# Projections, key rotation and the second layer norm's halves: an order of work in an attention and expert layer

## The chip, the cores and the metric

One core of a Trainium2 chip runs the kernel. The metric is the device time in microseconds, the median of several executions. A changed kernel is compared with the kernel before on the same chip.

## The reference

A batch of 8 sequences of 512 tokens with 512 features goes through one transformer layer with adaptive layer norms (shortened):

```python
mod = (_silu(L0_c) @ L0_wmod).reshape(8, 6, 1, -1)     # sa, ca, ga, sb, cb, gb
ga, gb = sign * maximum(abs(.), 0.25)
x = x + ga * attn(_layernorm(x) * (1 + ca) + sa)
x = x + gb * ffn(_layernorm(x) * (1 + cb) + sb)

# attn: 16 heads, latent keys and values (128) and queries (384)
kv_c = x @ W_kvd + b_kvd
keys_c, values, keys_r = kv_c @ W_ku, kv_c @ W_vu, _apply_rope(kv_c @ W_kr)
q_c = x @ W_qd + b_qd
queries_c, queries_r = q_c @ W_qu, _apply_rope(q_c @ W_qr)
scores = (queries . keys, both parts) * scale, causal
ctx = softmax(scores) @ values ; return ctx @ W_o + b_o

# ffn: a base product and 8 low-rank experts (rank 16), the best 2 by a router
result = x @ base_w.T + base_b
gate = top 2 of softmax(x @ router_w.T + router_b), normalised
return result + 2.0 * ((x @ lora_A) * gate) @ lora_B
```

## The kernel before

Every product is made of three: numbers are split into a high and a low part, and `three()` (lines 307 to 311) multiplies high by high, high by low and low by high. Each result in PSUM is read twice: ScalarE writes its high part (`m_hi`), VectorE then the low part and frees the bank (`m_free`). Products go through a ring of four banks `mb` in one fixed order; scores and base products have four banks `sk` of their own.

The order of every engine is written out by hand, and all follow the same list of stages; `Place` counts the stages and gives each wait its number. A wait for a bank is a wait for the stage four places back in the ring.

A batch has four groups of four heads. A head goes `query` (9 matmuls), `pack` (SyncE copies rotated queries and keys into `q2` and `kk`), four `score`s, row minimum on VectorE, exponential on ScalarE, reciprocal on VectorE, `normalise` on GpSimd, four `turn`s (transposes of the probabilities) and `context`. Each head's work is interleaved with the next one's. `project(t)` (12 matmuls) multiplies a group's contexts by `wvo`, four times a group and one group late. `wvo` has a single buffer of 2 MB; `after_project` on SyncE loads the next one when `project(3)` has read it. In a batch's last group `project(0)` to `project(3)` come early, so that the last group's own can follow behind it.

`spin(n, kind, half)` makes the rotated part of keys (`KK`, 3 matmuls a half) and queries (`QQ`, 9 matmuls a half) of a group; VectorE multiplies by cosine and sine, GpSimd adds (`spin_sum`), ScalarE takes the high and GpSimd the low part (`spin_lo`), and SyncE's `pack` waits for all four low parts.

While a batch's last group runs, the next batch's first layer norm, its features (`feature(c)`: four transposes, scale and shift, high and low part of 128 features of all tokens) and its latent products (`latent(m)`) are done. Behind the last group come `project(t)` with `gated`, `residual`, `residual_stats` and `normed` for each quarter of the tokens, then the next batch's `shift`, `query`, `shiftT`, `query`, the second layer norm's features 0 to 3, the next batch's first four scores, four `expert` products (13 matmuls of 136 columns each) and four base products (13 matmuls of 512 columns each). The features wait for all four quarters normalised (line 641, `ln_xn`). While experts and base run, VectorE works out the gates.

## Time and profile before

| | us |
|---|---|
| median of three runs | 2280.82 (2278.77 to 2281.82) |
| profiled execution | 2280.99 |
| its span on the core | 2279.2 |
| TensorE matmuls busy | 2070.8 (91%) |
| VectorE busy | 1395.0 (61%) |
| ScalarE busy | 853.0 (37%) |
| GpSimd busy | 835.6 (37%) |
| mean granted TensorE clock | 0.955 of full |

In the rows, PE is TensorE, DVE VectorE, ACT ScalarE, POOL GpSimd, SPq SyncE's queue. L309 to L311 are the three products of `three()`, and the tile names tell the stage: `mb<-wvo` is a projection, `mb<-qcT,wp` a query, `sk<-kvT,qa` the first part of a score, `mb<-cst,xn` a feature's transposes, `sk<-pT,hT` a base product, `mb<-pT,kvr` a context.

### The profile page before, as it was taken

The numbers are of one execution on the slowest core, as the hardware profiler recorded it, in microseconds if no ns is written. First come the engines' busy times: TensorE is split into PE (matmuls) and PEld (weight loads), VectorE is DVE, ScalarE is ACT, GpSimd is POOL, SyncE is SP. The second block draws the span as 40 slices with busy tenths as digits, with TensorE's granted clock in tenths as the row PEclk, the third lists the DMA queues.
The fourth block names the chain that finished last, engine by engine and source line by source line (L and its number), as shares of the span: only waits on it lengthen the run. The fifth ranks groups of instructions, "written<-read, shape, count | busy, mean of one in ns | idle before, by whom it ended". The sixth has DMA issues, their size and how long they took to land.

```text
span 2279.2 us, 31352 instructions
## 1 busy us (share of the span) xinstructions
PE 2070.8 (91%) x10860; PEld 1720.1 (75%) x10860; DVE 1395.0 (61%) x4057; ACT 853.0 (37%) x2155; POOL 835.6 (37%) x909
## 2 busy tenths in 40 slices
PE   5768989899899998999898998999898998999977
PEld 2247878788778887788787887788787887778866
DVE  4335656676565665666566765656656765656643
ACT  2224433254333443244332543334432443334431
POOL 2013431454244441444333541444314542435312
PEclk8888999999999999999999999999999999999998
DMA  8956553565436553555435564465625654365531
GB/s 331 369 176 154 144 138 105 155 183 141 126 132 186 133 151 124 162 163 155 126 122 160 155 156 144 140 164 133 167 88 161 180 147 121 133 184 139 149 113 71
DMA packets 115749, 352.20 MB, mean 155 GB/s; under 512 B 14066, under 2 KB 14226, under 8 KB 113544
## 3 DMA queue, kind: packets, MB, share of 16 engines
q1 hardware_dynamic: 112440, 339.08, 51.9%
q0 software_dynamic: 3152, 11.10, 1.3%
q8 instruction: 89, 1.46, 0.3%
q14 instruction: 68, 0.56, 0.1%
HBM read 220.03 MB, written 29.43 MB: 109 GB/s over the span
## 4 chain that ended last, share of the span: by engine, by line
PE 68%; DVE 10%; DMA 7%; ACT 7%; POOL 6%; issue 2%; SPq 1%; POOLq 0%; DVEq 0%; ACTq 0%
PE mb L309 14%; PE mb L311 14%; PE mb L310 14%; PE mb L416 5%; PE sk L309 5%; PE sk L311 4%; PE sk L310 4%; DMA wvo<-wvo_d 4%; PE sk L404 3%; PE sk L405 3%; DMA acc<-in_wmod 2%; ACT pr L904 2%; DVE pT L1201 2%; POOL rr L1645 2%; POOL acc L1664 2%
## 5 line engine op out<-in xcount | busy, mean ns | idle before, releaser
L1650 POOL TENSOR_TENSOR pr<-pr,rsm 128x128 f32<-128x128 f32 (+3 forms) x512 | 371.2, 726 | 1007.4 <-DVE rsm L1195 1003.5
L904 ACT ACTIVATE pr<-sk,nb 128x128 f32<-128x128 f32 (+3 forms) x512 | 270.9, 529 | 514.3 <-DVE nb L1187 513.7
L1201 DVE TENSOR_TENSOR pT<-mb,pT 128x128 fp32r<-128x128 f32 (+3 forms) x512 | 237.4, 484 | 91.8 <-ACT pT L911 91.1
L1184 DVE CUSTOM_DVE_ANT_0 sk<-sk,cst 128x128 f32<-128x128 f32 (+3 forms) x512 | 249.2, 487 | 31.7 <-PE sk L405 31.7
L911 ACT ACTIVATE pT<-mb 128x128 fp32r<-128x128 f32 (+3 forms) x512 | 204.9, 435 | 124.1 <-PE mb L416 116.9
L309 PE MATMUL sk<-kvT,qa 128*128 128x128 f32 (+3 forms) x512 | 198.6, 388 | 47.7 <-issue 22.0
L416 PE MATMUL mb<-cst,pr 128*128 128x128 f32 x1280 | 205.3, 276 | 5.2 <-DVE cxT L1128 2.6
L1130 DVE SCALAR_TENSOR_TENSOR qa<-mb,qbias,qa 128x512 fp32r<-128x512 f32 x128 | 96.0, 750 | 146.8 <-ACT qa L866 146.8
L1645 POOL TENSOR_TENSOR rr<-rr 128x512 fp32r<-128x512 f32 x128 | 167.1, 1322 | 23.5 <-ACT rr L899 23.5
L416 PEld LDWEIGHTS mb<-cst,pr 128*128 128x128 f32 x1280 | 152.3, 141 | 29.3 <-DVE cxT L1128 4.2
L311 PE MATMUL sk<-kvT,qa 128*128 128x128 f32 (+3 forms) x512 | 170.4, 333 | 0.0
L310 PE MATMUL sk<-kvT,qa 128*128 128x128 f32 (+3 forms) x512 | 170.1, 332 | 0.0
L404 PE MATMUL sk<-kk,q 128*128 128x128 f32 (+3 forms) x512 | 169.3, 331 | 0.0
L405 PE MATMUL sk<-kk,q 128*128 128x128 f32 (+3 forms) x512 | 168.9, 330 | 0.0
L309 PE MATMUL mb<-pT,kvr 128*128 128x512 f32 (+3 forms) x512 | 159.5, 311 | 8.4 <-DVE pT L1201 8.4
L1215 DVE TENSOR_TENSOR acc<-mb,acc 128x512 f32<-128x512 f32 x128 | 88.0, 687 | 127.9 <-PE mb L311 127.6
L311 PE MATMUL mb<-pT,kvr 128*128 128x512 f32 (+3 forms) x512 | 165.3, 323 | 0.0
L310 PE MATMUL mb<-pT,kvr 128*128 128x512 f32 (+3 forms) x512 | 165.1, 322 | 0.0
L309 PE MATMUL mb<-wvo,hT 128*128 128x512 f32 x256 | 109.6, 428 | 58.3 <-DMA wvo<-wvo_d 58.3
L309 PE MATMUL mb<-qcT,wp 128*128 128x512 f32 x384 | 156.1, 406 | 3.9 <-DVE qa L1130 3.9
L311 PE MATMUL mb<-qcT,wp 128*128 128x512 f32 x384 | 152.1, 396 | 0.0
L310 PE MATMUL mb<-qcT,wp 128*128 128x512 f32 x384 | 152.0, 396 | 0.0
(213 smaller groups left out, 4987.2 us busy)
## 6 DMA issues: line engine op xcount, KB each, us to landing
wvo<-wvo_d SPq DMA_DIRECT2D x32, 2048.0 KB, 10.4
kk<-rr SPq DMA_DIRECT2D x256, 256.0 KB, 4.6
wp<-wp_d SPq DMA_DIRECT2D x129, 384.0 KB, 4.4
q<-rr SPq DMA_DIRECT2D x256, 128.0 KB, 3.6
wr<-wr_d SPq DMA_DIRECT2D x33, 768.0 KB, 5.0
xn<-in_x SPq DMA_DIRECT2D x16, 1024.0 KB, 9.0
pT<-base_d SPq DMA_DIRECT2D x8, 2048.0 KB, 8.1
rr<-in_heads_w SPq DMA_DIRECT2D x16, 576.5 KB, 8.6
```

The source lines that it names most:

```text
L309: nc.tensor.matmul(o, a[HI], b[HI], start=first, stop=False, skip_group_check=True)
L310: nc.tensor.matmul(o, a[HI], b[LO], start=False, stop=False, skip_group_check=True)
L311: return nc.tensor.matmul(o, a[LO], b[HI], start=False, stop=last, skip_group_check=True)
L404: nc.tensor.matmul(ps, q2[:, j % 2, q], kk[:, j % 2, HI, 0:w], start=False, stop=False, skip_group_check=True)
L405: nc.tensor.matmul(ps, q2[:, j % 2, q], kk[:, j % 2, LO, 0:w], start=False, stop=True, skip_group_check=True).then_inc(s_full, 1)
L416: mm = nc.tensor.transpose(ps[:, k * P:(k + 1) * P], pr[:, j % 2, o + k * P:o + (k + 1) * P], idf)
L904: nc.scalar.activation(pr[:, j % 2, o:o + w], sk[i][:, 0:w], ACT.Exp, bias=nb[:, j % 2, i:i + 1], scale=-1.0, accum_out=sm[:, j % 2, i:i + ...
L911: nc.scalar.activation(pTv[:, HI, 0:i + 1, i * P:(i + 1) * P], mb[pl.slot("m")][:, 0:w].rearrange("p (k n) -> p k n", n=P), ACT.Copy).then ...
L1184: nc.vector.tensor_tensor_reduce(ps, ps, maskt[:, S - w:S], -SCALE, 3.0e38, ALU.add, ALU.min, nmx[:, j % 2, i:i + 1]).then_inc(s_min, 1)
L1201: nc.vector.tensor_tensor(pTv[:, LO, at[0], at[1]], mb[pl.slot("m")][:, 0:w].rearrange("p (k n) -> p k n", n=P), pTv[:, HI, at[0], at[1]], ...
L1645: nc.gpsimd.tensor_tensor(dst[LO], tmp[:, kind, half, :], dst[HI], ALU.subtract).then_inc(rot_lo, 1)
L1650: nc.gpsimd.tensor_tensor(pr[:, j % 2, o:o + w], pr[:, j % 2, o:o + w], rsm[:, j % 2, i:i + 1].broadcast_to([P, w]), ALU.mult).then_inc(p_ ...
```

## The change

Most of it is order, the same on every engine. In a batch's last group `project(0)` and `project(1)` move behind `query(h0 + 2)`. In middle groups `project(3)` moves ahead of `turn(3, 2)`, and in all but the last `query(h0 + 5)` behind `turn(3, 3)`; SyncE's `after_project` moves ahead of `after_query(h0 + 5)`. In the last group the first norm's features are spread out, `latent(3)` goes ahead of `latent(2)`, and the next batch's keys are rotated in front of the last context and its queries behind it. The second layer norm's features are no longer entered as four blocks of 128 features by 512 tokens, but as `half(cp, hf)`: 256 features by 256 tokens, the first two of which wait for two quarters of the tokens; `expert(t)` and, in the last batch, `base(t)` follow by halves too.

```diff
@@ -45,6 +45,7 @@
         "absorb": dict(m=2, hi=2),
         "normed": dict(var=1, xn=1),
         "feature": dict(m=1, hi=1, h=1),
+        "half": dict(m=1, hi=1, h=2),
         "latent": dict(m=1, hi=1),
         "kv_row": dict(m=1),
         "spin": dict(m=1),
...
@@ -318,6 +319,38 @@
                 mm.then_inc(m_full, 1)
                 pl.done("feature")
                 pl.mark(("h", c), "m")
+
+            def half(cp, hf):
+
+                ps = m_bank()
+                pe.wait_ge(ln_xn, pl.at("xn", 2 * hf - 2))
+                for k in range(2):
+                    for t in range(2):
+                        o, c = (2 * k + t) * P, 2 * cp + k
+                        mm = nc.tensor.transpose(ps[:, o:o + P], xn[:, 2 * hf + t, c * P:(c + 1) * P], idf)
+                mm.then_inc(m_full, 1)
+                pl.done("half")
+                pl.mark(("half", cp, hf), "m")
+
+            def expert(t):
+
+                ps = m_bank()
+                tok = slice(t * P, (t + 1) * P)
+                for c in range(NC):
+                    if t % 2 == 0 and c % 2 == 0:
+                        pe.wait_ge(m_free, pl.since(("half", c // 2, t // 2)))
+                    three(ps[:, 0:FW], [hT[:, hl, c, tok] for hl in (HI, LO)], [fa[:, hl, c, :] for hl in (HI, LO)], c == 0, False)
+                nc.tensor.matmul(ps[:, 0:FW], selr[:, :], brow[:, HID:HID + FW], start=False, stop=True,
+                                 skip_group_check=True).then_inc(m_full, 1)
+                pl.done("expert")
+
+            def base(t):
+
+                pe.wait_ge(s_exp, pl.at("s", t + 1))
+                tok = slice(t * P, (t + 1) * P)
+                for c in range(NC):
+                    three(sk[t][:, :], [hT[:, hl, c, tok] for hl in (HI, LO)], [basew[:, hl, c, :] for hl in (HI, LO)], c == 0, False)
+                nc.tensor.matmul(sk[t][:, :], selr[:, :], brow[:, 0:HID], start=False, stop=False, skip_group_check=True)
 
             def latent(m):
 
@@ -535,13 +568,13 @@
                 else:
                     score(1, 0)
                     score(1, 1)
-                    project(0)
                     turn(0, 2)
                     score(1, 2)
                     turn(0, 3)
                     score(1, 3)
+                    query(h0 + 2)
+                    project(0)
                     project(1)
-                    query(h0 + 2)
                     project(2)
                 context(n, 0)
 
@@ -563,23 +596,25 @@
                 if last and more:
                     pe.wait_ge(ln_xn, pl.at("xn"))
                     feature(0)
+                query(h0 + 3)
+                if last and more:
                     feature(1)
-                query(h0 + 3)
                 context(n, 1)
                 if last and more:
                     feature(2)
+
+
+                turn(2, 0)
+                turn(2, 1)
+                if last and more:
                     feature(3)
                     tell("feature", n)
-
-
-                turn(2, 0)
-                turn(2, 1)
                 score(3, 0)
                 score(3, 1)
+                turn(2, 2)
+                score(3, 2)
                 if last and more:
                     latent(0)
-                turn(2, 2)
-                score(3, 2)
                 turn(2, 3)
                 score(3, 3)
                 if not first and not last:
@@ -596,24 +631,25 @@
                 turn(3, 0)
                 turn(3, 1)
                 if not last:
-                    query(h0 + 5)
+                    if not first:
+                        project(3)
                     turn(3, 2)
                     score(0, 0)
                     score(0, 1)
                     turn(3, 3)
+                    query(h0 + 5)
                     score(0, 2)
                     score(0, 3)
-                    if not first:
-                        project(3)
                 else:
                     if more:
-                        latent(2)
+                        latent(3)
                     turn(3, 2)
                     if more:
-                        latent(3)
+                        latent(2)
                     turn(3, 3)
                     if more:
-                        spin(n + 1, QQ, 0, new=True)
+                        spin(n + 1, KK, 0, new=True)
+                        spin(n + 1, KK, 1)
                 context(n, 3)
 
             def batch(b, more):
@@ -625,9 +661,8 @@
                     group(n0 + g, False, False, more)
                 group(n0 + NG - 1, False, True, more)
                 if more:
+                    spin(n0 + NG, QQ, 0, new=True)
                     spin(n0 + NG, QQ, 1)
-                    spin(n0 + NG, KK, 0, new=True)
-                    spin(n0 + NG, KK, 1)
                 for t in range(NT):
                     project(t)
                     pl.done("residual")
@@ -635,41 +670,37 @@
                         kv_row(t)
                 if more:
                     shift()
+                half(0, 0)
+                half(1, 0)
+                if more:
                     query(NH * (b + 1))
                     shiftT()
                     query(NH * (b + 1) + 1)
-                pe.wait_ge(ln_xn, pl.at("xn"))
-                feature(0)
-                feature(1)
-                feature(2)
+                pe.wait_ge(sel_ready, 1)
+                pe.wait_ge(brow_in, 16)
+                pe.wait_ge(ff_in, pl.at("batch") * 16 + 16)
+                expert(0)
+                expert(1)
+                if not more:
+                    pe.wait_ge(base_in, pl.at("batch") * 16 + 16)
+                    base(0)
+                    base(1)
+                half(0, 1)
+                half(1, 1)
                 if more:
                     score(0, 0)
-                feature(3)
-                if more:
                     score(0, 1)
+                expert(2)
+                expert(3)
+                if more:
                     score(0, 2)
                     score(0, 3)
-                pe.wait_ge(ff_in, pl.at("batch") * 16 + 16)
-                for t in range(NT):
-                    ps = m_bank()
-                    tok = slice(t * P, (t + 1) * P)
-                    for c in range(NC):
-                        if t == 0:
-                            pe.wait_ge(m_free, pl.since(("h", c)))
-                        three(ps[:, 0:FW], [hT[:, hl, c, tok] for hl in (HI, LO)], [fa[:, hl, c, :] for hl in (HI, LO)], c == 0, False)
-                    if t == 0:
-                        pe.wait_ge(sel_ready, 1)
-                        pe.wait_ge(brow_in, 16)
-                    nc.tensor.matmul(ps[:, 0:FW], selr[:, :], brow[:, HID:HID + FW], start=False, stop=True,
-                                     skip_group_check=True).then_inc(m_full, 1)
-                    pl.done("expert")
-                pe.wait_ge(base_in, pl.at("batch") * 16 + 16)
-                for t in range(NT):
-                    pe.wait_ge(s_exp, pl.at("s", t + 1))
-                    tok = slice(t * P, (t + 1) * P)
-                    for c in range(NC):
-                        three(sk[t][:, :], [hT[:, hl, c, tok] for hl in (HI, LO)], [basew[:, hl, c, :] for hl in (HI, LO)], c == 0, False)
-                    nc.tensor.matmul(sk[t][:, :], selr[:, :], brow[:, 0:HID], start=False, stop=False, skip_group_check=True)
+                    pe.wait_ge(base_in, pl.at("batch") * 16 + 16)
+                    for t in range(NT):
+                        base(t)
+                else:
+                    base(2)
+                    base(3)
                 pe.wait_ge(mid_gated, pl.at("batch") + 1)
                 for k in range(2):
                     ps = m_bank()
@@ -817,10 +848,10 @@
                     pack(h0 + 4)
                     pack(h0 + 5)
                     after_query(h0 + 4)
+                    if not first:
+                        after_project(n - 1)
                     after_query(h0 + 5)
                     pack(h0 + 6)
-                    if not first:
-                        after_project(n - 1)
 
             def batch(b, more):
                 n0 = NG * b
...
@@ -875,6 +906,19 @@
                 act.wait_ge(h_mod, pl.at("h", 1))
                 nc.scalar.activation(hT[:, HI, c, :], ps[:, :], ACT.Copy).then_inc(m_hi, 1)
                 pl.done("feature")
+
+            def half(cp, hf):
+
+                ps = mb[pl.slot("m")]
+                act.wait_ge(m_full, pl.at("m", 1))
+                for k in range(2):
+                    o = 2 * NC + 2 * cp + k
+                    nc.scalar.activation(ps[:, k * 256:(k + 1) * 256], ps[:, k * 256:(k + 1) * 256], ACT.Identity,
+                                         bias=modb[:, o:o + 1], scale=modb[:, o + NC:o + NC + 1]).then_inc(h_mod, 1)
+                act.wait_ge(h_mod, pl.at("h", 2))
+                nc.scalar.activation(hT[:, HI, 2 * cp:2 * cp + 2, 256 * hf:256 * (hf + 1)],
+                                     ps[:, :].rearrange("p (c n) -> p c n", c=2), ACT.Copy).then_inc(m_hi, 1)
+                pl.done("half")
 
             def latent(m):
                 if m < NM:
...
@@ -1082,22 +1129,22 @@
                 group(n0 + NG - 1, False, True, more)
                 pl.done(*["project", "residual"] * NT)
                 if more:
+                    spun(n0 + NG, KK)
                     spun(n0 + NG, QQ)
-                    spun(n0 + NG, KK)
-                    pl.done("spin", "spin", "spin", "kv_row", "kv_row", "shift")
+                    pl.done("spin", "spin", "kv_row", "kv_row", "shift")
+                half(0, 0)
+                half(1, 0)
+                if more:
                     query(NH * (b + 1))
                     pl.done("shiftT")
                     query(NH * (b + 1) + 1)
-                    feature(0, 1)
-                    feature(1, 1)
-                    feature(2, 1)
-                    feature(3, 1)
+                pl.done("expert", "expert")
+                half(0, 1)
+                half(1, 1)
+                pl.done("expert", "expert")
+                if more:
                     for i in range(NT):
                         score(0, i)
-                else:
-                    for c in range(NC):
-                        feature(c, 1)
-                pl.done(*["expert"] * NT)
                 act.wait_ge(gate_max, pl.at("batch") + 1)
                 nc.scalar.activation(sc[:, 1, :], sc[:, 0, :], ACT.Exp).then_inc(gate_exp, 1)
                 pl.done(*["gate_step"] * GATE_STEPS)
...
@@ -1584,32 +1640,33 @@
                         normed(t - 2)
                 if more:
                     shift()
+                residual_stats(3)
+                half(0, 0)
+                normed(2)
+                half(1, 0)
+                normed(3)
+                if more:
                     query(NH * (b + 1))
-                    residual_stats(3)
-                    normed(2)
                     shiftT()
-                    normed(3)
                     query(NH * (b + 1) + 1)
-                    feature(0)
-                    feature(1)
-                    feature(2)
+                expert(0)
+                expert(1)
+                half(0, 1)
+                half(1, 1)
+                if more:
                     dve.wait_ge(m_free, pl.since("shiftT"))
                     score(0, 0)
-                    feature(3)
                     score(0, 1)
                     reciprocal(0, 0)
+                expert(2)
+                expert(3)
+                if more:
+                    reciprocal(0, 1)
                     score(0, 2)
-                    reciprocal(0, 1)
                     score(0, 3)
                     reciprocal(0, 2)
                     reciprocal(0, 3)
-                else:
-                    residual_stats(3)
-                    normed(2)
-                    normed(3)
-                    for c in range(NC):
-                        feature(c)
-                experts()
+                gates()
                 for k in range(2):
                     dve.wait_ge(m_hi, pl.at("hi", 1))
                     at = slice(k * 256, (k + 1) * 256)
@@ -1742,15 +1799,18 @@
                 for g in range(NG):
                     group(n0 + g, g == NG - 1, more)
                 if more:
+                    spin_sum(n0 + NG, KK)
+                    spin_lo(n0 + NG, KK, 0)
+                    spin_lo(n0 + NG, KK, 1)
                     spin_sum(n0 + NG, QQ)
-                    spin_sum(n0 + NG, KK)
                 for t in range(NT):
                     residual(t, pl.at("batch") * 32 + (48 if more else 32))
+                    if more and t == 0:
+                        spin_lo(n0 + NG, QQ, 0)
+                        spin_lo(n0 + NG, QQ, 1)
                     if t >= 1:
                         rstd_of(t - 1, 1)
                         pl.done("residual")
-                    if more:
-                        spin_lo(n0 + NG, (QQ, QQ, KK, KK)[t], t % 2)
                 rstd_of(NT - 1, 1)
                 pl.done("residual")
                 if more:
```

ScalarE and VectorE follow the same order as TensorE; their hunks are left out where they only repeat it.

## Rows read from the trace of the kernel before

**Rows 1.** TensorE's waits: for what, us, times, longest.

```profile
PE mb L309 <- DMA wvo<-wvo_d: 58.3, 8, 7.9
...
PE sk L309 <- issue: 22.0, 6, 3.7
...
PE mb L317 <- DVE xn L1262: 11.7, 8, 5.9
...
PE mb L317 <- DVE hT L1128: 7.9, 14, 0.6
```

**Rows 2.** Timeline of TensorE: start us, us, instruction, count, idle before.

```profile
1107.10 0.48 PE L309 MATMUL mb<-qcT,wp 128*128 128x512 f32 x1
...
1126.37 0.77 PE L309 MATMUL mb<-wvo,hT 128*128 128x512 f32 x1 [6.83 <-DMA wvo<-wvo_d]
...
1131.56 0.49 PE L416 MATMUL mb<-cst,pr 128*128 128x128 f32 x3
...
1134.37 0.40 PE L309 MATMUL mb<-wvo,hT 128*128 128x512 f32 x1
...
1137.12 0.39 PE L309 MATMUL mb<-qcT,wp 128*128 128x512 f32 x1
```

**Rows 3.** Four stretches: us, busy (count) by engine, PEclk, DMA, GB/s.

```profile
1126.30:1131.50 5.20, 5.13 (x12) 4.02 (x13) 0.00 (x0) 0.00 (x0) 0.00 (x0) 0.50 0.01 3
1210.50:1217.00 6.50, 6.50 (x24) 6.13 (x25) 3.04 (x13) 2.80 (x8) 0.82 (x2) 0.51 0.93 270
2205.00:2224.00 19.00, 13.44 (x83) 11.44 (x82) 9.71 (x29) 8.36 (x22) 3.93 (x5) 1.00 0.23 76
2240.00:2255.00 15.00, 13.97 (x64) 13.29 (x62) 3.67 (x7) 5.07 (x8) 0.00 (x0) 0.50 0.00 1
```

**Rows 4.** Timeline of SyncE's queue: first group, middle group, batch's end.

```profile
1006.33 0.99 SPq L751 DMA_DIRECT2D kk<-rr  x1
...
1116.45 0.59 SPq L718 DMA_DIRECT2D wvo<-wvo_d  x1
...
1205.76 1.02 SPq L751 DMA_DIRECT2D kk<-rr  x1
```

**Rows 5.** The page's DMA issues: count, KB, median us to landing.

```profile
wvo<-wvo_d SPq DMA_DIRECT2D x32, 2048.0 KB, 10.4
kk<-rr SPq DMA_DIRECT2D x256, 256.0 KB, 4.6
```

**Rows 6.** Timeline of TensorE: first group, last context, batch's end.

```profile
1011.97 0.31 PE L309 MATMUL sk<-kvT,qa 128*128 128x128 f32 x1
...
1016.29 0.47 PE L309 MATMUL mb<-pT,kvr 128*128 128x512 f32 x1 [0.44 <-DVE pT L1201]
...
1179.55 0.40 PE L309 MATMUL mb<-pT,kvr 128*128 128x512 f32 x1
...
1198.93 0.40 PE L309 MATMUL mb<-qcT,wp 128*128 128x512 f32 x1
...
1205.27 1.53 PE L317 MATMUL mb<-cst,xn 128*128 128x128 f32 x12 [0.83 <-DVE xn L1262]
1210.51 0.44 PE L309 MATMUL sk<-kvT,qa 128*128 128x128 f32 x1 [3.71 <-issue]
...
1222.82 0.44 PE L309 MATMUL sk<-pT,hT 128*128 128x512 f32 x1
```

**Rows 7.** Timeline of GpSimd at the batch's end.

```profile
1193.80 1.29 POOL L1664 TENSOR_TENSOR acc<-acc,xn 128x512 f32<-128x512 f32 x1
...
1202.57 1.28 POOL L1645 TENSOR_TENSOR rr<-rr 128x512 fp32r<-128x512 f32 x1
```

**Rows 8.** Timeline of VectorE at the batch's end.

```profile
1178.60 0.68 DVE L1201 TENSOR_TENSOR pT<-mb,pT 128x512 fp32r<-128x512 f32 x1
...
1199.99 0.97 DVE L1262 TENSOR_SCALAR xn<-acc,mv,rstd 128x512 f32<-128x512 f32 x1
...
1207.37 0.69 DVE L1128 TENSOR_TENSOR hT<-mb,hT 128x512 fp32r<-128x512 f32 x1 [1.42 <-ACT hT L876]
```

94 lines of the change are left out of this document (51 added, 43 removed).

## The prediction

> **What bounds the kernel now.** I read first who waited for whom on TensorE, because one batch repeats eight times and TensorE is busy nearly everywhere; so the gaps and the slow stretches are what an order of work can win. [rows 1] lists them: 58.3 us in eight waits for `wvo` (each 7 to 8 us), 22.0 us in six waits of up to 3.7 us put down to "issue", 11.7 us for the normalised rows, 7.9 us for banks of the first layer norm's features. Then the timeline of TensorE around one `wvo` wait [rows 2], the granted clock of the stretches behind the gaps [rows 3], SyncE's issues and the landing times [rows 4, 5], and last the stage at a batch's end on each engine [rows 6 to 8]. A batch is some 263 us long (the score at 1210.51 in rows 6 has its like that much earlier and later), and batch 3 stands for all of them.
>
> Two things cost time. **The wait for `wvo`:** `project(0)` of a last group starts at 1126.37 after 6.83 us of nothing, and the load it waits for was issued only at 1116.45 [rows 2, 4]. Behind the gap the clock is 0.50 (1.2 GHz), so its twelve matmuls take from 1126.37 to 1131.56, 5.2 us, where the twelve of `project(1)` take 2.75 us (1134.37 to 1137.12) [rows 2, 3]. **The batch's end:** TensorE stops 0.83 us for the normalised rows and 3.71 us before `score(0, 0)` [rows 6]. The latter is called "issue", but the score needs the pack of rotated keys: GpSimd's last low part of the rotation starts at 1202.57 [rows 7], the second key pack is issued at 1205.76 [rows 4], and packs land 4.6 us after issue [rows 5], which is 1210.4. Behind it 6.5 us run at clock 0.51 [rows 3], which at full clock are some 3.3 us: 3.2 us lost.
>
> **Part 1, projections.** Middle groups: `project(3)` goes ahead of `turn(3, 2)`, the query of head 5 behind `turn(3, 3)`, and SyncE's wait for `project(3)` with the `wvo` load ahead of that query's load and of the pack. Before, the query began at 1107.10 [rows 2]. In the new order `project(3)` begins at 1107.10, ends at 1109.9, and the load goes out at 1110.1 instead of 1116.45 (nothing on SyncE's queue stands ahead of it that is still waiting). With 10.4 us to landing [rows 5] it is there at 1120.5. Last group: `project(0)` now stands behind two turns, two scores and a query. The two turns and scores take 2.8 us (1131.56 to 1134.37), a query 2.1 us like nine twelfths of `project(1)` [rows 2]; the old arrival was 1126.37 - 6.83 = 1119.54, the new one 1124.4. So the load is 3.9 us early and the wait goes: 58.3 us, and 8 x (5.19 - 2.75) = 19.5 us of slow clock, **77.8 us**. What it triggers: the query's weight load and one pack are now issued behind 2 MB of `wvo`; both are wanted well over 8 us later, in the next group, so I cost them at nothing. Should they be late, it is up to the same 3.7 us a group that a late pack costs today [rows 6]. VectorE meets `project(0)` behind four statistics instructions instead of between them; a projection takes TensorE 2.75 us, so its bank is asked for again only some 10 us later. I take nothing.
>
> The Trainium skill prices a slow stretch in "TensorE: Matmul & The Clock Gate", section Terms: the loss is the throttled time times the share of the clock that is withheld. Here that is an estimate of 8 x 5.2 x 0.5 = 20.8 us where the rows give 19.5; by it the forecast would be 1.3 us lower, 2174 us. The rows agree with it to 6%.
>
> **Part 2, first groups.** They have no projection, so moving the query leaves `turn(3, 2)` and `score(0, 0)` earlier: 1011.97 - 2.1 = 1009.8 instead of 1011.97 [rows 6]. Its second key pack is issued at 1006.33 [rows 4] and lands 4.6 us later, at 1010.9: a new wait of 1.1 us. Against it the query now covers the turn in front of the last context, where a wait of 0.44 us stood [rows 6]. Eight times: **5 us lost** (bounds: 0 if the pack lands in 3.5 us, 15 if each takes another microsecond).
>
> **Part 3, key rotation.** Keys are rotated in front of the last context and queries behind it. In front of the context, which began at 1179.55 [rows 6], stood nine matmuls, now six of 0.23 us, so TensorE is there at 1178.85. The turn's low part that the context needs ends at 1178.60 + 0.68 = 1179.3 on VectorE [rows 8]: with the signal's way 0.6 us of new wait each. GpSimd gains: both key parts are subtracted before the first residual, and the two query parts follow directly behind that residual, where three more residuals stood between; the last low part now ends behind residual 1's old start, near 1195 (1193.80 is that start [rows 7]), instead of 1203.85. SyncE issues the packs behind the `ff` load, which waits for `project(3)` and so for 1198.93 - 2.1 = 1196.8 [rows 6]: the second key pack goes out near 1199.5 instead of 1205.76, and even at twice the median landing it is there by 1208.7.
>
> **Part 4, the halves.** No column is added: sixteen transposes stay sixteen, four experts and four base products stay. Per half ScalarE has three instructions for two, some 0.2 us more. From the end of `shift` (1198.93) to the first base product (1222.82) are 23.9 us [rows 6]. Less 0.83, 3.71 and 3.2 us there are 16.2 us of work and small restarts. In the new order:
> - `half(0, 0)` comes directly behind `shift` and needs rows 0 and 1 normalised. VectorE does row 1 from 1199.99 for 0.97 us [rows 8]: a wait of 2.0 us at 1198.93. This is the new first thing that is late.
> - two queries and the transposed shift (4.6 us) cover what ScalarE and VectorE do to the first half, and experts 0 and 1 find it ready.
> - `half(0, 1)` and `half(1, 1)` are covered by only two scores (1.3 us). From a feature's transposes (1205.27) to the end of VectorE's part (1207.37 + 0.69) are 2.8 us for the first and 1.3 us for each more [rows 6, 8]. Expert 2 so waits about 0.6 us for the first pair of columns and 0.6 us for the second: 1.2 us.
> - `score(0, 0)` comes at about 1209.7, when the pack is there; the low clock behind the old gap goes.
> So 16.2 + 2.0 + 1.2 = 19.4 us instead of 23.9: 4.5 us, less the 0.6 us of part 3, **3.9 us in each of seven batches, 27.3 us**. Bounds: 0 (VectorE, which now has two halves between normalisations, passes all on) and 7 us a batch (no wait at the halves). I take the middle, as each wait above is read off its own row. That 2.0 us doesn't bring the low clock is taken from 2205 to 2224, where 5.6 us of idle time in several gaps of at most 1.5 us left it at 1.00 [rows 3].
>
> **Part 5, small ones.** The features of the first norm are spread among other work; of their 7.9 us of bank waits [rows 1] I take 3 back (bounds 0 and 8; the last feature now meets the bank of the context before it). The last batch has nothing to cover the halves but base products: its wait for the rows is 5.9 us [rows 1] and would be about 3.5 us, while expert 2 waits 2.5 us more without scores; 15 us at clock 0.50 [rows 3] would be some 10. Together 3 us won (bounds -3 and +8).
>
> **Sum:** 77.8 + 27.3 + 3 + 3 - 5.3 = 105.8 us. The profiled execution took 2280.99 us with a span of 2279.2 and stands 0.17 us from the median of 2280.82. 2280.99 - 105.8 = **2175 us**.
>
> **Rivals.**
> 1. The second norm's stage gives nothing: the wait of VectorE's normalisation takes the place of the pack's, as each `normed` now stands behind a half. For it: VectorE works without a gap there today. Against it: the pack's wait has a separate cause that does go. Then 2175 + 27 = 2202 us. Chance 0.15.
> 2. `wvo` still lands late, because it now shares the DMA engines with packs and weights: 3 us left each time, with or without slow clock behind it: 2175 + 24 = 2199 to 2175 + 8 x 5.4 = 2218 us. Against it: the slack of 3.9 us. Chance 0.08.
> 3. Slower: the wait at `half(0, 0)` and the short groups behind it bring the clock to 0.50, as in the last batch, where transposes and experts with small gaps ran so for over 15 us [rows 3]. Held until the base products it costs 15 us a batch, 7 x 15 = 105 us, and eats the whole gain: 2280 us, the same. If it lasts through the base products (52 matmuls of 0.23 us, 11.9 us) too, it costs 7 x 26.9 = 188 us: 2363 us, slower than before. It decides from 106 / 7 = 15.1 us of work at half clock in each batch. Against it: denser work stands around. Chances 0.02 for the same and 0.03 for slower.
> 4. The new order does more than costed (fewer bank waits, an undisturbed second norm): 7 x 2.5 + 5 us more, 2152 us. Chance 0.10.
> That the change does something else than it says is not a case of its own: it is an order of instructions, and the diff shows it.
>
> For rival 3 the Trainium skill has a rule of its own, in "TensorE: Matmul & The Clock Gate", section "A second HAM failure mode: psum-queue depth-cycling": short idle moments between groups of matmuls that cycle through banks can make the clock swing between its two levels. No stretch of this trace shows that at full clock; the gaps of up to 1.5 us from 2205 to 2224 speak against it.
>
> **How the numbers follow.** The forecast itself, 2161 to 2189, has a chance of 0.62. Rivals 1 and 2 lie on its upper side with 0.23, rival 4 below with 0.10, rival 3 above with 0.05. A range of 2155 to 2209 takes in the forecast, rival 1 and most of rival 2 and leaves out about 0.17. A measurement of this kernel tells 0.2% (4.6 us) from no change: faster 0.95, same 0.02, slower 0.03.
>
> **What would show it.** Right: no wait for `wvo` on TensorE, the load issued some 6 us earlier within its group, clock 1.00 in the last groups; at a batch's end no gap before `score(0, 0)`, about 2 us before the first transposes of `half(0, 0)` and about 1 us in expert 2; near 1.1 us for a pack in first groups. Wrong: a gap of over 3 us at a half with clock 0.5 behind it, a batch longer than 250 us, or waits for `wvo` that are left.

## The result, and the profile after

The changed kernel takes 2213.21 us (median of four runs, 2208.45 to 2217.44) against 2279.8 us before (2277.09 to 2281.82): ratio **0.9708, interval 0.9684 to 0.9732**. The forecast was 2175 us with a range up to 2209. It is faster, but 38 us of the expected 106 are missing. The profiled execution took 2217.44 us, its span is 2215.6 us, and the mean granted clock is 0.967 (before 0.955).

TensorE's waits, as in [rows 1] (for what, us in total, times, longest):

```profile
PE mb L330 <- DVE xn L1317: 20.2, 8, 3.5
...
PE mb L310 <- DVE hT L1188: 14.6, 17, 2.1
...
PE sk L310 <- DVE pT L1256: 8.8, 8, 1.2
...
PE mb L449 <- DVE hT L1175: 6.0, 7, 0.9
```

No line for `wvo` is left; 58.3 us of waits are gone. L330 is the halves' transposes, L310 with `hT` the experts, `sk L310` with `pT` the first score of a first group, L449 with `hT` a turn that stands behind a feature of the first norm. The load that answers to [rows 4] in the same batch, TensorE's first product that reads it [rows 2], and the landing times [rows 5]:

```profile
1083.40 0.38 SPq L749 DMA_DIRECT2D wvo<-wvo_d  x1
```

```profile
1097.56 0.39 PE L310 MATMUL mb<-wvo,hT 128*128 128x512 f32 x1
```

```profile
wvo<-wvo_d SPq DMA_DIRECT2D x32, 2048.0 KB, 8.0
kk<-rr SPq DMA_DIRECT2D x256, 256.0 KB, 4.6
```

With 8.0 us to landing the weights are there at 1091.4, 6 us early (the forecast had 3.9). The batch's end, which answers to [rows 6], in a batch whose clock stays whole (TensorE: start, us, instruction, count, idle before):

```profile
660.53 1.06 PE L330 MATMUL mb<-cst,xn 128*128 128x128 f32 x8 [2.39 <-DVE xn L1317]
...
672.17 0.30 PE L310 MATMUL mb<-cxT,hT 128*128 128x136 f32 x1 [0.94 <-DVE hT L1188]
...
673.60 0.33 PE L310 MATMUL mb<-cxT,hT 128*128 128x136 f32 x1 [0.56 <-DVE hT L1188]
...
677.98 0.40 PE L310 MATMUL sk<-pT,hT 128*128 128x512 f32 x1
```

From the end of `shift` (660.53 - 2.39 = 658.14) to the first base product are 19.8 us, where the prediction says 19.4. So the waits are where they were forecast and nearly of the size. What differs from it is the clock behind them. First the same waits in expert 2 three batches further on, then four stretches of these later batches (busy us and count by engine, PEclk, DMA, GB/s):

```profile
1432.47 0.30 PE L310 MATMUL mb<-cxT,hT 128*128 128x136 f32 x1 [0.95 <-DVE hT L1188]
...
1433.90 0.48 PE L310 MATMUL mb<-cxT,hT 128*128 128x136 f32 x1 [0.57 <-DVE hT L1188]
...
1437.38 0.41 PE L310 MATMUL mb<-cxT,hT 128*128 128x136 f32 x1
```

```profile
1167.65:1170.50 2.85, 2.85 (x11) 2.66 (x12) 1.63 (x6) 1.69 (x4) 0.81 (x2) 0.50 1.01 245
```

```profile
1123.20:1127.00 3.80, 3.80 (x20) 3.80 (x19) 3.07 (x11) 2.14 (x6) 0.00 (x0) 0.57 0.52 171
```

```profile
1433.90:1441.30 7.40, 7.40 (x30) 7.17 (x31) 2.79 (x13) 1.18 (x5) 1.01 (x2) 0.56 0.27 106
1441.30:1450.00 8.70, 8.70 (x40) 7.15 (x40) 5.75 (x33) 1.52 (x5) 2.92 (x3) 1.00 0.43 90
```

TensorE is busy in these stretches without a gap, and yet in the first three it runs all or most of the time at 1.2 instead of 2.4 GHz: behind `half(0, 0)` (1167.65), behind the first norm's features (1123.20), and behind the waits in expert 2 (1433.90). I call such a stretch a slow stretch. In the kernel before, they lay behind the `wvo` and pack waits [rows 3], and one of 3.4 us behind two short waits at the first norm:

```profile
367.60 0.66 PE L317 MATMUL mb<-cst,xn 128*128 128x128 f32 x4 [0.51 <-DVE hT L1128]
368.87 0.66 PE L317 MATMUL mb<-cst,xn 128*128 128x128 f32 x4 [0.61 <-DVE hT L1128]
```

```profile
370.00:374.00 4.00, 3.87 (x16) 3.64 (x17) 2.96 (x11) 2.55 (x7) 0.00 (x0) 0.57 0.70 257
```

To compare kernels I read the granted clock of all stretches of 10 us from 200 to 2100 us, which leaves out the start and the end of the last batch, and add 2 x (1 - clock) x 10 us: the time at half clock in one execution. What it costs is at most half of that.

| kernel | median us | ratio (interval) | us at half clock |
|---|---|---|---|
| before | 2279.8 | | 119 |
| changed | 2213.2 | 0.971 (0.968 to 0.973) | 68 |
| e1_projections | 2214.0 | 0.971 (0.970 to 0.973) | 61 |
| e2_whole_features | 2182.4 | 0.957 (0.956 to 0.959) | 27 |
| e3_fill_halves | 2195.1 | 0.963 (0.960 to 0.965) | 27 |
| e4_fill_all | 2194.3 | 0.963 (0.961 to 0.965) | 14 |
| e9_fill_first | 2185.7 | 0.959 (0.957 to 0.961) | 0 |
| e5_order | 2176.7 | 0.955 (0.953 to 0.957) | 14 |
| e8_first_norm | 2208.0 | 0.969 (0.967 to 0.972) | 44 |
| e6_order_first | 2168.3 | 0.952 (0.950 to 0.954) | 3 |
| e10_query_back | 2181.1 | 0.957 (0.955 to 0.959) | 3 |
| e11_score_back | 2191.0 | 0.962 (0.960 to 0.963) | 34 |
| e12_both_back | 2201.9 | 0.967 (0.965 to 0.968) | 41 |
| e7_whole_order | 2165.6 | 0.951 (0.949 to 0.953) | 0 |

The ratios are against the kernel before on the same chip, which took 2277.4 to 2280.3 us on the four chips of the experiments. Rows of different chips are better compared by ratio than by median; where that matters, the text says so.

In the changed kernel the 68 us lie so: 27 behind the first norm's features, 14 behind `half(0, 0)`, 27 behind expert 2's waits. Half of it is 34 us. What it really costs can be read from its batches, which all do the same work. From the first `sk<-cxT` product of one batch to that of the next (440.55, 691.23, 946.33, 1199.82, 1454.56, 1708.10, 1966.20) the first takes 250.7 us with no slow stretch, and the other five 253.5 to 258.1 us with 6.8 to 17 us each at half clock. Together these five lose 21.6 us for 51 us at half clock; at that rate the 68 us cost 29 us. In the kernel before, part of the 119 us lay in idle time of the gaps themselves, where it cost nothing.

### The profile page after: what moved, and what is told of

It is laid out like the page before. It is cut to its first block, busy times and chain, and to the rows that moved or that the text cites. A ratio compares the mean times of both kernels' runs of the same rounds, so it can differ in the third digit from the quotient of the medians.

```text
span 2215.6 us, 31416 instructions
## 1 busy us (share of the span) xinstructions
PE 2064.9 (93%) x10860; PEld 1719.4 (78%) x10860; DVE 1406.9 (63%) x4057; ACT 861.3 (39%) x2187; POOL 828.1 (37%) x909
## 4 chain that ended last, share of the span: by engine, by line
PE 76%; DVE 12%; ACT 7%; DMA 3%; issue 1%; POOL 1%; SPq 0%; POOLq 0%; DVEq 0%; ACTq 0%
PE mb L310 15%; PE mb L312 15%; PE mb L311 15%; PE sk L310 5%; PE mb L449 5%; PE sk L311 5%; PE sk L312 5%; PE sk L438 3%; PE sk L437 3%; DVE pT L1256 2%; DMA acc<-in_wmod 2%; ACT pr L948 2%; DVE sk L1239 2%; PE mb L504 1%; DVE nb L1242 1%
## 5 line engine op out<-in xcount | busy, mean ns | idle before, releaser
L310 PE MATMUL sk<-kvT,qa 128*128 128x128 f32 (+3 forms) x512 | 195.6, 382 | 30.3 <-DMA kk<-rr 15.8
L449 PE MATMUL mb<-cst,pr 128*128 128x128 f32 x1280 | 207.2, 278 | 12.4 <-DVE hT L1175 6.0
L449 PEld LDWEIGHTS mb<-cst,pr 128*128 128x128 f32 x1280 | 151.7, 141 | 35.4 <-DVE hT L1175 7.4
L312 PE MATMUL sk<-kvT,qa 128*128 128x128 f32 (+3 forms) x512 | 169.0, 330 | 0.0
L311 PE MATMUL sk<-kvT,qa 128*128 128x128 f32 (+3 forms) x512 | 168.8, 330 | 0.0
L310 PE MATMUL mb<-pT,kvr 128*128 128x512 f32 (+3 forms) x512 | 160.8, 314 | 7.8 <-DVE pT L1256 7.8
L310 PE MATMUL mb<-qcT,wp 128*128 128x512 f32 x384 | 158.6, 413 | 0.0
L312 PE MATMUL mb<-qcT,wp 128*128 128x512 f32 x384 | 154.0, 401 | 0.0
L311 PE MATMUL mb<-qcT,wp 128*128 128x512 f32 x384 | 153.9, 401 | 0.0
L1242 DVE TENSOR_SCALAR nb<-nmx,cb 128x1 f32<-128x1 f32 x512 | 139.8, 273 | 18.5
```

Source lines behind the costliest of these rows:

```text
L310: nc.tensor.matmul(o, a[HI], b[HI], start=first, stop=False, skip_group_check=True)
L311: nc.tensor.matmul(o, a[HI], b[LO], start=False, stop=False, skip_group_check=True)
L312: return nc.tensor.matmul(o, a[LO], b[HI], start=False, stop=last, skip_group_check=True)
L449: mm = nc.tensor.transpose(ps[:, k * P:(k + 1) * P], pr[:, j % 2, o + k * P:o + (k + 1) * P], idf)
```

## The experiments

My theory after this reading, **A**: the short waits that the change brings or keeps lower the clock behind them. Its rival **B**: the waits cost only themselves, and the missing time is elsewhere (a part's gain sized too large, or a clock that falls wherever it likes). A theory **C** or **D** is told in the expectation of the run that tests it.

**The first cut: which part lost it.** e1_projections is the kernel before with parts 1 and 2 alone. Its core on TensorE, in a last group and in all groups but the last; SyncE, ScalarE and VectorE follow:

```diff
-                    project(0)
                     turn(0, 2)
                     score(1, 2)
                     turn(0, 3)
                     score(1, 3)
+                    query(h0 + 2)
+                    project(0)
                     project(1)
-                    query(h0 + 2)
...
-                    query(h0 + 5)
+                    if not first:
+                        project(3)
                     turn(3, 2)
                     score(0, 0)
                     score(0, 1)
                     turn(3, 3)
+                    query(h0 + 5)
...
-                    if not first:
-                        project(3)
```

> The kernel before with parts 1 and 2 of the change alone: the projections, the wvo load and the queries of head 5 in their new places; the batch's end, the key rotation and the features stay as before. By the prediction's parts 1 and 2 this is 2280.99 - 77.8 + 5.3 = 2208 us, with no wait for wvo and clock 1.00 in the last groups. Theory A (the missing 38 us of the change were lost at the short waits that its other parts bring or leave): 2208 us, within 6, so about as fast as the whole change, 2213 us. Theory B (the missing time was lost in part 1, whose gain I sized too large): 2240 us or more, with the clock below 1.00 in the last groups.

Measured: 2214.0 us, as fast as the whole change. Parts 1 and 2 gave 65.6 us (2279.7 - 2214.0) of the 72.5 forecast, and parts 3 to 5 together next to nothing instead of 33. Theory B's 2240 us fell. The 6 us over the forecast are not fully accounted for: a slow stretch of 3.4 us stands in six of the first groups, where the kernel before has none (10 us by half), but behind the old pack waits there are some 7 us fewer.

**Halves or whole.** e2_whole_features is the changed kernel with the second norm's features whole, as before, and the rest of the order kept:

```diff
-                half(0, 0)
-                half(1, 0)
                 if more:
                     query(NH * (b + 1))
                     shiftT()
                     query(NH * (b + 1) + 1)
+                pe.wait_ge(ln_xn, pl.at("xn"))
+                feature(0)
+                feature(1)
+                feature(2)
+                if more:
+                    score(0, 0)
+                feature(3)
...
```

> The changed kernel with the second norm's features whole again, four banks of one group of columns each, and experts and base products behind all of them; projections and key rotation stay as changed. TensorE loses the 2.4 us at the first half and the 1.5 us in expert 2 and gets back one wait of about 0.8 us for the normalised rows, so 2.4 us a batch by the prediction's own terms (19.4 against 17.0 us). Theory A (short waits bring the low clock, at three places of a batch, two of them at the halves): 7 x 2.4 = 17 us and some two thirds of the 34 us of slow clock go, 2175 us. Theory B (the waits alone count, the clock drops by itself whatever the order): 2213 - 17 = 2196 us. Theory C (halves let experts start earlier, which pays): slower than 2213 us.

Measured: 2182.4 us. So the key rotation's new place, with the first norm's new order, gave 31.6 us (2214.0 - 2182.4), and **entering the second norm by halves cost 30.8 us** (2213.2 - 2182.4). About half of that is waits: a batch without a slow stretch takes 248.6 us here (1435.53 to 1684.13) against 250.7, so 2.1 us a batch, near the expected 2.4; the rest goes with the 41 us less at half clock. Theory C fell. The time stands between A and B: 27 us at half clock are left, and a wait that I had not seen came: the transposed shift waits for VectorE in each of seven batches, 6.5 us in all.

```profile
PE mb L318 <- DVE xn L1306: 9.2, 8, 5.9
...
PE mb L410 <- DVE pr L1206: 6.5, 7, 1.0
```

**Work put into the waits.** e3_fill_halves adds matmuls that nobody needs:

```diff
+            def fill(ps, n, cols=slice(0, 512)):
+
+                for _ in range(n):
+                    mm = nc.tensor.matmul(ps[:, cols], wqd[:, HI, 0, 0:P], wk[:, HI, cols], start=True, stop=True, skip_group_check=True)
+                return mm
+
             def half(cp, hf):
 
                 ps = m_bank()
+                if cp == 0 and hf == 0:
+                    fill(ps, 10)
...
                 for c in range(NC):
+                    if t == 2 and c == 0:
+                        fill(ps, 4)
+                    if t == 2 and c == 2:
+                        fill(ps, 4, slice(256, 512))
```

> The changed kernel with matmuls added in TensorE's waits at the halves: 10 of 512 columns (2.2 us) in the bank of half(0, 0) ahead of its wait for the rows, 4 of 512 and 4 of 256 columns (0.9 and 0.4 us) in the bank of expert 2 ahead of its two waits. What they write is overwritten by the work that follows, so nothing is computed from them. Theory A (the idle time of these waits brings the low clock behind them): the clock stays at 1.00 from shift to the base products, only the slow stretches at the first norm's features are left: about 20 us less, 2193 us, although TensorE has 8 x 3.5 us more to do. Theory B (the clock falls for another cause, or the low clock costs nothing here): no gain, 2213 to 2220 us.

Measured: 2195.1 us, 18 us faster with 28 us more matmul work (8 x 3.5 us). (The four in the middle of expert 2 start a new sum in its bank, so what expert 2 computes is wrong in this kernel, against what the expectation says; the number and order of its products are as before.) A batch without a slow stretch takes 250.7 us here (1443.47 to 1694.14) as in the changed kernel, so the added work costs nothing in the waits and the whole gain is clock. Half clock fell from 68 to 27 us, which is 20.5 us by half of it; the two profiled executions differ by 2217.44 - 2195.79 = 21.7 us. Theory B fell: the low clock is the cost, and without the idle time it isn't there.

e4_fill_all adds seven more in `turn(2, 0)` of the last groups, and e9_fill_first ten in `turn(3, 2)` of the first groups, where they overwrite a third of the turned probabilities:

```diff
-                turn(2, 0)
+                turn(2, 0, 7 if last and more else 0)
...
-                    turn(3, 2)
+                    turn(3, 2, 10 if first else 0)
```

> The changed kernel with the added matmuls of e3_fill_halves and seven more of 256 columns (0.75 us) in turn(2, 0) of each last group, where TensorE waits for the first norm's features. Again nothing is computed from what they write; the four in the middle of expert 2 now accumulate into unread columns instead of starting a new sum. Theory A (idle time of about 1 us brings the low clock at each place by itself): the stretches of 3.4 us at half clock that e3_fill_halves kept near the first norm's features go too, 5 to 8 of them at 1.7 us each: 2195 - 11 = 2184 us. Theory B (these stretches have another cause): 2195 us or up to 6 more.

> e4_fill_all with ten more added matmuls of 256 columns (1.1 us) in turn(3, 2) of each first group, in TensorE's new wait for the second key pack. Nothing is computed from them. e4_fill_all kept four slow stretches of 3.4 us between 200 and 2120 us, and all four lie in first groups behind that wait. Theory A (idle time of about 1 us can bring the low clock wherever it stands): no slow stretch is left before the last batch, the span is 4 x 1.7 = 7 us shorter, and the median falls to about 2188 us. Theory B (the clock falls a few times in a run whatever the waits): the four turn up elsewhere, 2194 to 2200 us.

Measured: 2194.3 us for the first, no gain over e3_fill_halves by median or ratio, and a miss of 10 us. In its profiled execution the first norm's slow stretches went, and four others of 3.4 us were there, all in first groups. That execution took 2190.5 us, 5.3 us less than e3's profiled one; the other three took 2192.9 to 2196.2, and why stays open. The added work isn't it, as a batch without a slow stretch still takes 250.7 us. This is such a place, TensorE and the stretches around it:

```profile
469.21 0.55 PE L461 MATMUL mb<-cst,pr 128*128 128x128 f32 x3 [0.38 <-DVE qa L1191]
470.92 0.30 PE L310 MATMUL sk<-kvT,qa 128*128 128x128 f32 x1 [1.17 <-DVE pT L1270]
...
473.59 0.78 PE L310 MATMUL mb<-qcT,wp 128*128 128x512 f32 x1
```

```profile
466.00:471.00 5.00, 3.46 (x22) 2.79 (x20) 3.41 (x10) 2.89 (x7) 1.87 (x2) 1.00 0.93 193
471.00:476.00 5.00, 5.00 (x22) 4.57 (x23) 2.16 (x8) 1.51 (x5) 0.40 (x1) 0.66 0.75 186
```

The wait of 1.17 us is the one of part 2, for the second key pack. e9_fill_first filled it too: 2185.7 us, 8.6 us less, and **no slow stretch is left** from 200 to 2120 us. Four places bring the low clock (the first half, expert 2, the first norm, first groups), and each lost it when it was filled.

**Real work in the waits.** e5_order adds nothing and moves three pieces:

```diff
+                    query(NH * (b + 1))
                 half(0, 0)
                 half(1, 0)
                 if more:
-                    query(NH * (b + 1))
...
                     score(0, 1)
+                    score(0, 2)
                 expert(2)
                 expert(3)
                 if more:
-                    score(0, 2)
...
                 turn(2, 0)
+                if last and more:
+                    score(3, 0)
+                    score(3, 1)
                 turn(2, 1)
...
-                score(3, 0)
-                score(3, 1)
+                else:
+                    score(3, 0)
+                    score(3, 1)
```

> The changed kernel with three pieces of work moved into the waits: the next batch's first query ahead of half(0, 0), score(0, 2) ahead of expert 2, and score(3, 0) and score(3, 1) between turn(2, 0) and turn(2, 1) ahead of feature(3) of the first norm. Nothing is added or left out. The query (2.1 us) covers the wait of 2.4 us at the half, the score (0.6 us) part of the 1.5 us in expert 2: 7 x 2.5 = 18 us of idle time. Theory A (idle time brings the low clock): most of the 34 us of slow clock go too, so 2213 - 18 - 25 = 2170 us, clock 1.00 through the batch's end. Theory B (the clock is not tied to these waits): 2195 us with slow stretches as before it.

> The changed kernel with score(3, 0) and score(3, 1) of each last group between turn(2, 0) and turn(2, 1), ahead of feature(3) of the first norm; the halves stay as changed. Theory A (each place brings its own slow stretches): the first norm's share goes, about six stretches of 3.4 us, 10 us, and 3 us of waits: 2213 - 13 = 2200 us, with the slow stretches at the halves as before it. Theory B (the places hang together, one kept wait is enough to bring the low clock somewhere in the batch): 2210 us.

Measured: e5_order 2176.7 us, 36.5 us faster than the change. What is left at half clock are four stretches of 3.4 us, again in first groups. e8_first_norm, the third move alone, took 2208.0 us, nearer to theory B's 2210 than to A's 2200. Its gain of 5.2 us by median is 4 us by ratio, and the two intervals overlap (0.967 to 0.972 against 0.968 to 0.973), so it isn't clear of noise. In its profiled execution the 27 us behind the first norm went, but two stretches in first groups came, which that of the changed kernel had not. So the places are not independent: a slow stretch that goes at one can come at another.

e6_order_first also puts the query back ahead of `turn(3, 2)` in first groups, and e7_whole_order does the same with the features whole (e2_whole_features with the moves of e8_first_norm and e6_order_first):

```diff
                     if not first:
                         project(3)
+                    else:
+                        query(h0 + 5)
                     turn(3, 2)
...
                     turn(3, 3)
-                    query(h0 + 5)
+                    if not first:
+                        query(h0 + 5)
```

> e5_order, and in first groups the query of head 5 ahead of turn(3, 2), where the kernel before had it. It covers the wait of 1.1 us for the second key pack and gives back one of 0.4 us before the last context: 8 x 0.8 = 6 us less, 2171 us. If the order of these two makes no difference to what is late, 2177 us.

> e2_whole_features with the orders of e8_first_norm and e6_order_first: the second norm's features whole, two scores ahead of the first norm's last feature, the query of head 5 ahead of turn(3, 2) in first groups. From 2182 us: 6 us for the first groups, about 5 x 1.7 = 8 us of slow clock and 3 us of waits at the first norm: 2165 us. If halves with their waits covered are worth something by themselves, this stays above e6_order_first (2171 us); if they are not, it lies at or below it.

Measured: 2168.3 and **2165.6 us, the fastest of all, 5% faster than before** (0.951, 0.949 to 0.953) and 48 us faster than the change. Their intervals overlap, so the times show no worth of halves whose waits are covered. (A batch without a slow stretch takes 247.6 us in e6_order_first and 248.1 in e7_whole_order, so they may be worth 0.5 us a batch; but in its profiled execution e6_order_first still has a slow stretch of 3.4 us and, just behind 2100 us, one of 6.8.) The step from e5_order to e6_order_first is 8.3 us by median and 6.4 by ratio, with intervals that just overlap; a batch without a slow stretch gets 0.5 us shorter, and the four slow stretches of first groups go. In e7_whole_order the stage from the end of `shift` to the base products takes 17.9 us instead of 19.8 (1142.58 is the first query behind `shift`), and its clock is whole from 464 to 2110 us:

```profile
1142.58 0.40 PE L310 MATMUL mb<-qcT,wp 128*128 128x512 f32 x1
...
1145.80 0.42 PE L410 MATMUL mb<-cst,pr 16*128 16x16 f32 x4 [0.95 <-DVE pr L1216]
...
1148.96 1.53 PE L318 MATMUL mb<-cst,xn 128*128 128x128 f32 x12 [0.46 <-DVE xn L1316]
...
1155.64 0.33 PE L310 MATMUL mb<-cxT,hT 128*128 128x136 f32 x1 [0.31 <-DVE hT L1174]
1160.49 0.44 PE L310 MATMUL sk<-pT,hT 128*128 128x512 f32 x1
```

```profile
464.00:2110.00 1646.00, 1600.38 (x8789) 1365.09 (x8788) 1114.45 (x3266) 681.52 (x1760) 665.81 (x725) 1.00 0.54 155
```

**Which of the two waits at the batch's end.** From e6_order_first three kernels go back to the change's order: e10_query_back the query alone, e11_score_back `score(0, 2)` alone, e12_both_back both.

```diff
                 if more:
                     shift()
-                    query(NH * (b + 1))
                 half(0, 0)
                 half(1, 0)
                 if more:
+                    query(NH * (b + 1))
```

```diff
                     score(0, 1)
-                    score(0, 2)
                 expert(2)
                 expert(3)
                 if more:
+                    score(0, 2)
```

> e6_order_first with the next batch's first query back behind both first halves, where the change has it; all else as in e6_order_first. TensorE gets back the wait of 2.4 us at half(0, 0) where 0.3 us is left, 7 x 2.1 = 15 us. Theory A (this wait also brings the low clock in about half of the batches or more, 3.4 to 6.8 us at a time): another 7 to 14 us, so 2168 + 15 + 10 = 2193 us. Theory B (the wait alone counts): 2183 us with no slow stretch behind the half.

> e6_order_first with score(0, 2) back behind expert(3), where the change has it; the query stays ahead of half(0, 0). TensorE gets back up to 1 us of wait in expert 2 where 0.8 us is left in e6_order_first, at most 7 x 0.7 = 5 us. Theory C (after e10_query_back, which had the wait of 2.4 us at the half in all batches and no slow stretch behind it: the low clock needs both, the wait at the half and the two in expert 2 some 8 us later): no slow stretch, 2168 + 5 = 2173 us. Theory D (the waits in expert 2 bring it alone): 2173 + 7 x 2 = 2187 us.

> e10_query_back with score(0, 2) back behind expert(3) as well: the batch's end exactly as in the change, with the first norm's features and the first groups in their better order. Waits as in the change there (2.4, 0.9 and 0.6 us). Theory C (the low clock needs the wait at the half and those in expert 2 together): slow stretches at the batch's ends as in e8_first_norm, 2181 + 4 + 7 x 2 = 2199 us. Theory D (the waits in expert 2 alone): also 2199 us, told apart by e11_score_back. If neither, and it was the waits in first groups or at the first norm that the others lack: 2185 us without slow stretches.

Measured: 2181.1, 2191.0 and 2201.9 us. In e10_query_back the wait of 2.4 us costs no more than it is longer, 12.7 us by median (10.9 by ratio) for seven times 2.1, and theory A, which asked for 25 us, failed there. In six of seven batches the clock (third number from the end, ahead of DMA share and GB/s) stays whole behind it; this is one of them:

```profile
654.48 1.06 PE L330 MATMUL mb<-cst,xn 128*128 128x128 f32 x8 [2.39 <-DVE xn L1327]
...
667.55 0.33 PE L310 MATMUL mb<-cxT,hT 128*128 128x136 f32 x1 [0.57 <-DVE hT L1198]
```

```profile
650.00:654.00 4.00, 2.09 (x10) 0.67 (x7) 3.83 (x12) 0.00 (x0) 3.00 (x3) 1.00 0.73 213
654.00:660.00 6.00, 5.52 (x30) 4.49 (x31) 4.87 (x11) 3.65 (x7) 1.30 (x3) 1.00 1.02 243
660.00:666.00 6.00, 6.00 (x51) 5.70 (x49) 2.23 (x6) 3.02 (x6) 0.00 (x0) 1.00 1.02 314
```

e11_score_back has 0.33 us at the half, but both waits in expert 2, and a slow stretch behind them in six of seven batches. One of the six, and then the same waits and the 8.5 us behind them in the batch that has none:

```profile
659.32 0.30 PE L310 MATMUL mb<-cxT,hT 128*128 128x136 f32 x1 [0.94 <-DVE hT L1198]
660.74 0.33 PE L310 MATMUL mb<-cxT,hT 128*128 128x136 f32 x1 [0.56 <-DVE hT L1198]
```

```profile
656.00:659.50 3.50, 2.56 (x23) 2.38 (x22) 0.99 (x2) 2.60 (x6) 0.00 (x0) 1.00 0.99 276
659.50:668.00 8.50, 7.94 (x35) 7.55 (x35) 3.54 (x14) 1.66 (x6) 1.01 (x2) 0.60 0.60 238
```

```profile
410.78 0.30 PE L310 MATMUL mb<-cxT,hT 128*128 128x136 f32 x1 [0.94 <-DVE hT L1198]
412.20 0.33 PE L310 MATMUL mb<-cxT,hT 128*128 128x136 f32 x1 [0.56 <-DVE hT L1198]
```

```profile
412.20:420.70 8.50, 8.49 (x49) 7.55 (x50) 5.44 (x22) 2.70 (x9) 2.88 (x4) 1.00 0.69 217
```

It costs 22.7 us over e6_order_first: 7 x 0.94 = 6.6 us of wait, and 34 - 3 = 31 us at half clock, 15.5 us. Theory C of these runs, that it takes both waits, fell; theory D, that expert 2's alone can bring it, stands. e12_both_back is 20.8 us slower than e10_query_back. But its 41 us at half clock lie otherwise than theory D says: in every second batch there are 3.4 us behind the half and 6.8 us behind expert 2, and in the three batches between them, with the same waits, none. How many of the seven batches' ends have a slow stretch behind each place:

| kernel | behind the wait of 2.4 us at the half | behind the two in expert 2 |
|---|---|---|
| changed | 4 of 7 | 4 of 7 |
| e12_both_back | 4 of 7 | 4 of 7 |
| e10_query_back | 1 of 7 | |
| e11_score_back | | 6 of 7 |

So the wait at the half, nearly harmless in e10_query_back, is not so in e12_both_back, although ahead of it both do the same work; they differ only in whether `score(0, 2)` stands ahead of or behind expert 2 and 3, some 13 us later. In these runs no slow stretch is left where the idle time is gone, but idle time by itself doesn't settle whether one comes. What else decides it wasn't tested.

## Why the prediction was wrong

**The step that failed** is in part 4: "That 2.0 us doesn't bring the low clock is taken from 2205 to 2224, where 5.6 us of idle time in several gaps of at most 1.5 us left it at 1.00." I took from one stretch that short waits leave the clock alone, and the sum then prices every short wait at its length, with nothing for the clock behind it. From 200 to 2100 us the changed kernel spends 68 us at half clock, which cost some 29 us. Rival 3 named the mechanism, but priced it only as held to the base products in every batch and gave it 0.05. In truth it came in stretches of 3.4 to 6.8 us in some of the batches.

That this one stretch was quiet was luck. In the changed kernel the same place of the last batch has the same gaps (1.41, 0.73, 1.50 and 1.50 us, where the kernel before has 1.39, 0.74, 1.50 and 1.50), and there the clock falls for 3.4 us:

```profile
2145.02 0.47 PE L310 MATMUL mb<-pT,kvr 128*128 128x512 f32 x1 [1.41 <-DVE pT L1256]
...
2150.70 0.77 PE L310 MATMUL mb<-pT,kvr 128*128 128x512 f32 x1 [1.50 <-DVE pT L1256]
```

```profile
2150.00:2154.00 4.00, 3.30 (x12) 3.04 (x12) 0.56 (x1) 0.00 (x0) 0.00 (x0) 0.57 0.00 0
```

And the prediction's other sentence on it, that no stretch of the trace shows such a fall behind short gaps, was a misreading: the kernel before has one from 370 to 374 us, behind waits of 0.51 and 0.61 us (shown above).

For the very wait that part 4 speaks of, e10_query_back mostly bears it out (clock whole in six of seven batches), but in the changed kernel four stretches of 3.4 us stand behind it. The two waits in expert 2, which bring 27 us at half clock, were forecast at 0.6 us each, and their clock wasn't weighed at all. Nor was that at the first norm, which has another 27 us.

The profiled execution's miss is 2217.4 - 2175 = 42.4 us. Of the 13 us that the clock leaves, 7 x 0.4 = 2.8 us are the wait at the half, 7 x 0.3 = 2.1 us those in expert 2, and 3 us the waits at the first norm that didn't shrink. The rest wasn't taken apart.

Point by point:

- **Part 1** (77.8 us): right in mechanism and nearly in size. No wait for `wvo`, and no slow projections. With part 2, 65.6 us measured against 72.5.
- **Part 2** (5.3 us lost): the wait is there, 1.0 to 1.2 us, with 0.39 us more before it. Its price was too small where the clock falls behind it: undoing the move gave 6 to 8 us (e5_order to e6_order_first).
- **Part 3**: no wait for a pack is left at the batch's end. The new wait before the last context is 0.4 us (forecast 0.6).
- **Part 4** (27.3 us): stage of 19.8 us against 19.4 where the clock is whole. But the comparison that the numbers held ready was not made: by the same terms, whole features with the keys rotated early come to 16.2 + 0.83 = 17.0 us, less than the halves' 19.4. So the 4.5 us and 2.4 more came from part 3, and the halves only gave some back; in the runs they cost 30.8 us (e2_whole_features).
- **Part 5** (6 us): nothing at the first norm, where 0.5, 0.9 and 0.2 us of waits stand and the clock falls behind them. The last batch's wait for rows is 3.5 us, as forecast, and expert 2 waits 2.4 us there against 2.5; but expert 0, directly behind the first halves, waits 1.7 us that the sum didn't have.
- **Rivals 1 and 2**: the nearest in time (2202 us, and 2199 to 2218 us, which takes in the measured time), but not what happened: the pack's wait did go, and `wvo` landed early.

The Trainium skill's rule of "TensorE: Matmul & The Clock Gate", section "A second HAM failure mode: psum-queue depth-cycling", that short idle moments between groups of matmuls can make the clock swing, stood beside rival 3, to which I gave 0.05. The rows of the changed kernel agree with it: idle of 0.5 to 2.4 us between groups, and a clock of 0.50 to 0.57 behind. The price in its section Terms, throttled time by the share withheld, gives an estimate of 20.5 us from the 41 us that e3_fill_halves took away, and the profiled executions differ by 21.7 us. By the batches of the changed kernel it is somewhat high: an estimate of 25.6 us for 51 us, where 21.6 us were lost.

## What to carry to other kernels

Where TensorE is busy nine tenths of the time, price each new wait twice: as it stands, and with a slow stretch of 3.4 to 6.8 us behind it, which loses a little under half of its length. One quiet stretch elsewhere is no proof that the clock holds; look through the whole trace for the opposite. Look first for work without a dependence on the wait (here a query, a score) to put into it: three such moves brought 36.5 us, more than the halving cost. And before an operation is split so that a part of it can start sooner, cost the unsplit one in the same new order: here what gained at the batch's end was an earlier pack, and the split only brought three waits in place of one.

## What the runs showed of the hardware

- **Short waits can lower the clock, and the same wait doesn't do so each time.** Behind two waits of 0.94 and 0.56 us between matmuls of 136 columns there are 3.4 to 6.8 us at half clock in six of seven batches of e11_score_back (0.60 over 8.5 us in the one shown), and 6.8 us in four of seven of the changed kernel and of e12_both_back. 2.4 us in front of the half's transposes left the clock at 1.00 in six of seven batches of e10_query_back, and lowered it in four of seven of the other two. So the length of a gap alone tells neither way; what else the places and kernels differ in wasn't taken apart.
- **Useless matmuls can pay.** 28 us of them in idle time (e3_fill_halves) made the kernel 18 us faster, and a batch without a slow stretch got no longer (250.7 us in both).
- **Time at half clock cost 0.42 of its length** in the batches of the changed kernel (21.6 us for 51 us).
- **Where the clock falls differs from batch to batch of one program**, with equal waits: in the changed kernel the batch from 464.26 to 714.96 takes 250.7 us with no slow stretch, the one from 1731.82 to 1989.94 258.1 us with 17 us of them. Its executions also spread more (2208.5 to 2217.4) than those of e2_whole_features (2180.3 to 2183.5). In e12_both_back every second batch has 10.2 us of them and takes some 5 us longer (943.09 to 1193.23, 250.1 us; 1193.23 to 1448.07, 254.8 us).
- Why the first norm's features, with 1.4 us of waits in the kernel before and 1.5 us after, had a slow stretch in one of seven batches then and have one in six now stays open; only the effect was tested.
